# Attention kernel: one PSUM copy moved from VectorE to ScalarE, and two instructions reordered on VectorE and GpSimd

## The chip, the core and the metric

The kernel runs on one core of one Trainium2 chip. The time is device microseconds of one execution; lower is better. The engines are called PE (TensorE, matmuls), DVE (VectorE), ACT (ScalarE), POOL (GpSimd) and SP (SyncE, whose queue issues the DMAs here).

## The reference

The input x has shape (64, 128, 128, 64) in float32: 8192 rows of 128 positions with 64 channels. Each row is a sequence with one attention head over its 128 positions.

```
xn = (x - moving_mean) * rsqrt(moving_var + 0.001) * gamma + beta
q, k, v = xn @ Wq + bq, xn @ Wk + bk, xn @ Wv + bv
attn = softmax(q @ k^T / 8)          # per row, 128 x 128
out  = xn + (attn @ v) @ Wo + bo
```

## The kernel before

At the start the normalisation and the biases are folded into the weights. What is left per row is: g = Wg x^T (Wg joins Wq and Wk), scores = x g, a softmax whose bias per position is a sum over x times a weight row plus the row maximum, u = (probs x)^T, o = u^T Wo' (Wo' joins Wv and Wo), a division by the sum of the exponentials, and the addition of the scaled x.

The 8192 rows are worked on in 1024 groups of 8. All matmuls are float32; PE runs each as two passes, apart from the transposes, which take one. Every engine runs a software pipeline of its own, a function `step(r, t, peeled)` for step t, in which each piece of work belongs to group t plus or minus an offset. The order of the lines in `step` is the order in the engine's queue, and semaphores (in rings of four) tie the engines together. Steps at the start and the end are written out, and between them a loop runs over blocks of 8 steps.

The order within step t is:

- PE: scores(t) (L496), u(t-2) (L507), transposes of the first four probability tiles of t-1 (L483), g(t+1) (L523), the first of four output matmuls of t-2 (L531), transposes of the second four tiles of t-1 (L483), the other three output matmuls of t-2 (L542). The two halves of the transposes use the same PSUM tile `probsT_ps`. L531 waits for `u_kept`, the signal of DVE's uT copy; L483 of the second half waits for the last exponential and for the copy of the first half.
- DVE: attn(t-3) (L396), row maximum(t) (L402), uT(t-2) (L411), top sum(t) (L418), negated top(t) (L421), constant(t+1) (L427), the transpose xT(t+2) (L435), the second-half copy probsT(t-1) (L443), the reciprocal of the sums(t-2) (L448).
- ACT: the first-half copy probsT(t-1) (L308), exponential 0 of t (L294), the copy g(t+1) (L316), exponentials 1 to 7 of t (L294).
- POOL: x_weighted(t+2) (L256), y(t-3) (L265), x_scaled_rows(t+2) (L272).
- SP: four loads of x_quads(t+4) (L205), the load of x_in(t+4) (L194), the store of y(t-3) (L212), which waits for POOL's y.

The top sum needs the maximum, and the negated top needs the top sum; both signals come from DVE itself. x_scaled_rows reads what x_weighted wrote, on POOL itself. The exponentials of t wait for the negated top; u(t-1), at the next step, waits for the second-half copy.

Of the kernel before, what the change touches and what calls it, by code (L numbers as in the profile page):

```python
# [6 lines left out]
ALU = mybir.AluOpType  # L7
ACT = mybir.ActivationFunctionType
# [3 lines left out]
GROUP = 8  # L12
# [5 lines left out]
def build(nc: bass.Bass, x, gamma, beta, mean, var, wq, bq, wk, bk, wv, bv, wo, bo, out):  # L18
    B, H, W, C = x.shape
# [11 lines left out]
    with ExitStack() as ctx:  # L31
# [106 lines left out]
        def uses(r, n):  # L138
            k = n // SEMS + 1
            return 2 * r + k if isinstance(r, int) else r.uses[k]  # L140
# [16 lines left out]
        def parts(n):  # L157
            return n % SEMS

        probsT_rows = probsT_ps[:].rearrange("p (s w) -> p s w", s=HALF)  # L160

        block = ctx.enter_context(nc.Block())

        def pipeline(eng, step, dma=False):
# [9 lines left out]
        def exists(r, n, peeled):  # L174
            return not peeled or 0 <= group(r, n) < N
# [59 lines left out]
        @block.gpsimd  # L235
        def _(pool):
            nc.gpsimd.memset(ident[:], 0.0).then_inc(pool_const, 1)
            nc.gpsimd.memset(w_g[:], 0.0).then_inc(pool_const, 1)
            nc.gpsimd.memset(w_o[:], 0.0).then_inc(pool_const, 1)
            pool.wait_ge(pool_const, POOL_CONSTS)  # L240
            nc.gpsimd.affine_select(out=ident[:], in_=ident[:], compare_op=ALU.not_equal, fill=1.0, base=0,
                                    pattern=[[-1, 128]], channel_multiplier=1).then_inc(pool_const, 1)

            weights_b = row_weights[:, None, :, :].broadcast_to([128, GROUP, 2, C])
            bias_b = out_bias[:, None, :].broadcast_to([128, GROUP, C])
            pool.wait_ge(dve_setup, DVE_READY)

            def step(r, t, peeled):
                n = t + 2
                if exists(r, n, peeled):  # L250
                    s = parts(n)
                    pool.wait_ge(x_loaded[n % 8], load_uses(r, n))
                    if exists(r, n - 2, peeled):
                        pool.wait_ge(const_found[parts(n - 2)], uses(r, n - 2))
                        pool.wait_ge(x_scaled[parts(n - 2)], uses(r, n - 2))
                    nc.gpsimd.tensor_tensor(x_weighted[:, n % 2, :, 0:2 * C].rearrange("p s (h c) -> p s h c", h=2), x_in[:, n % 8, :, None, :].broadcast_to([128, GROUP, 2, C]),  # L256
                                            weights_b, ALU.mult).then_inc(x_weighed[s], 1)
                n = t - 3
                if exists(r, n, peeled):
                    s = parts(n)  # L260
                    pool.wait_ge(attn_kept[s], uses(r, n))
                    pool.wait_ge(x_scaled[s], uses(r, n))
                    if exists(r, n - 4, peeled):
                        pool.wait_ge(y_stored[s], dma_uses(r, n - 4))
                    nc.gpsimd.tensor_tensor(y[:, s], attn[:, s], x_scaled_rows[:, n % 8], ALU.add).then_inc(y_found[s], 1)  # L265
                n = t + 2
                if exists(r, n, peeled):
                    s = parts(n)
                    pool.wait_ge(x_weighed[s], uses(r, n))
                    if exists(r, n - 8, peeled):  # L270
                        pool.wait_ge(y_found[s], uses(r, n - 8))
                    nc.gpsimd.tensor_tensor(x_scaled_rows[:, n % 8], x_weighted[:, n % 2, :, 0:C], bias_b,  # L272
                                            ALU.add).then_inc(x_scaled[s], 1)

            pipeline(pool, step, dma=True)

        @block.scalar
        def _(act):
            act.wait_ge(dve_setup, ROW_VAR)
            nc.scalar.activation(col_tmp[:, 1:2], col_tmp[:, 0:1], ACT.Sqrt).then_inc(act_setup, 1)  # L280
            nc.scalar.activation(row_tmp[:, 1, :], row_tmp[:, 0, :], ACT.Sqrt).then_inc(act_setup, 1)

            def exponentials(r, n, peeled, rows):
                if not exists(r, n, peeled):
# [16 lines left out]
            def step(r, t, peeled):  # L301
                n = t - 1
                if exists(r, n, peeled):
                    s = parts(n)
                    act.wait_ge(probsT_a_made[s], uses(r, n))
                    if exists(r, n - 2, peeled):
                        act.wait_ge(u_made[parts(n - 2)], uses(r, n - 2))
                    nc.scalar.activation(probsT[:, n % 2, 0:HALF, :], probsT_rows, ACT.Copy).then_inc(probsT_a_kept[s], 1)  # L308
                exponentials(r, t, peeled, range(0, 1))
                n = t + 1  # L310
                if exists(r, n, peeled):
                    s = parts(n)
                    act.wait_ge(g_made[s], uses(r, n))
                    if exists(r, n - 4, peeled):
                        act.wait_ge(scores_made[s], uses(r, n - 4))
                    nc.scalar.activation(g[:, s].rearrange("p k w -> p (k w)"), g_ps[:],  # L316
                                         ACT.Identity, bias=g_bias[:, 0:1]).then_inc(g_kept[s], 1)
                exponentials(r, t, peeled, range(1, 2))
                exponentials(r, t, peeled, range(2, GROUP))

            act.wait_ge(dve_setup, DVE_READY)
# [3 lines left out]
        def _(dve):  # L325
# [62 lines left out]
            def step(r, t, peeled):  # L388
# [10 lines left out]
                if exists(r, n, peeled):  # L399
# [2 lines left out]
                    nc.vector.tensor_reduce(row_stat[:, s, :, ROW_MAX].rearrange("p (h k) -> p h k", h=2),  # L402
                                            score_ps[n % 2][:].rearrange("p h (k w) -> p h k w", k=PAIRS),
                                            AX_X, ALU.max).then_inc(max_found[s], 1)
                n = t - 2
                if exists(r, n, peeled):
                    s = parts(n)
                    dve.wait_ge(u_made[s], uses(r, n))
                    if exists(r, n - 2, peeled):
                        dve.wait_ge(o_made[parts(n - 2)], uses(r, n - 2))  # L410
                    nc.vector.tensor_copy(uT[:, n % 2], u_ps[:].rearrange("p (k w) -> p k w", k=PAIRS)) \  # L411
                        .then_inc(u_kept[s], 1)
                n = t
                if exists(r, n, peeled):
                    s = parts(n)
# [4 lines left out]
                    dve.wait_ge(top_found[s], uses(r, n))  # L420
                    nc.vector.tensor_reduce(neg_top[:, s, :], row_stat[:, s, :, ROW_CONST:NEG_SUM + 1], AX_X,  # L421
                                            ALU.add).then_inc(neg_top_found[s], 1)
                n = t + 1
                if exists(r, n, peeled):
                    s = parts(n)
# [4 lines left out]
                if exists(r, n, peeled):  # L430
                    s = parts(n)
                    dve.wait_ge(quads_loaded[s], quad_uses(r, n))
                    if exists(r, n - 4, peeled):
                        dve.wait_ge(scores_made[s], uses(r, n - 4))
                    nc.vector.transpose(xT[:, s].rearrange("p k w -> p (k w)"),  # L435
                                        x_quads[:, s].rearrange("p k w -> p (k w)")).then_inc(xT_kept[s], 1)
                n = t - 1
                if exists(r, n, peeled):
                    s = parts(n)
                    dve.wait_ge(probsT_b_made[s], uses(r, n))  # L440
                    if exists(r, n - 2, peeled):
                        dve.wait_ge(u_made[parts(n - 2)], uses(r, n - 2))
                    nc.vector.tensor_copy(probsT[:, n % 2, HALF:GROUP, :], probsT_rows).then_inc(probsT_b_kept[s], 1)  # L443
                n = t - 2
                if exists(r, n, peeled):
                    s = parts(n)
# [120 lines left out]
```

## Time and profile before

| | us |
|---|---|
| median of 3 runs | 5053.68 (5053.56 to 5053.89) |
| the profiled execution | 5053.89 |
| its span, first to last instruction | 5052.1 |
| PE busy | 5019.6 |
| POOL busy | 4859.6 |
| DVE busy | 4779.7 |
| ACT busy | 4119.9 |

The span is that of the profiled execution. Busy is the time in which at least one instruction of the engine was open. Matmuls are pipelined and the ends of their records are modelled, so neighbouring records overlap; starts are the safer reading. In a timeline an instruction may also start before the record of the one ahead on its engine has ended. A row with a count (x4) merges neighbouring instructions of one kind, and its duration is that of all of them.

### The profile page before, as it was taken

Reading aid. Unit: us, or ns where it says so; the run is one execution under the profiler, and the core shown is the slowest. Engines: PE = TensorE matmul, PEld = TensorE weight load, DVE = VectorE, ACT = ScalarE, POOL = GpSimd, SP = SyncE. Lnnn points to the kernel's source line nnn. Section 1 sums busy time; section 2 is a strip of 40 time slices with the busy share of each in tenths; the row PEclk is TensorE's granted clock in tenths of the full one; section 3 lists DMA queues with packets and bytes.
Section 4 is the critical chain, followed back from the end, with each engine's and each line's share of the span. In section 5 each row is a group of like instructions: output and inputs, shape, how many; then the busy total and the mean of one; then the engine's idle time right before and its main releaser. Section 6 shows DMA issues by size and latency. Waiting matters only on the chain.

```text
span 5052.1 us, 172721 instructions
## 1 busy us (share of the span) xinstructions
PE 5019.6 (99%) x51224; PEld 4098.7 (81%) x51224; DVE 4779.7 (95%) x9250; ACT 4119.9 (82%) x18436; POOL 4859.6 (96%) x3080
## 2 busy tenths in 40 slices
PE   7999999999999999999999999999999999999999
PEld 6888888888888888888888888888888888888887
DVE  7999999999999999999999999999999999999998
ACT  6888888888888888888888888888888888888887
POOL 7999999999999999999999999999999999999998
PEclk9999999999999999999999999999999999999999
DMA  6888888888888888888888888888888888888886
GB/s 134 162 161 161 161 161 161 161 161 160 162 160 161 161 161 161 161 161 161 161 161 161 160 161 161 161 160 161 160 161 161 161 161 161 161 161 161 161 161 136
DMA packets 4294235, 806.26 MB, mean 160 GB/s; under 512 B 4294208, under 2 KB 4294208, under 8 KB 4294208
## 3 DMA queue, kind: packets, MB, share of 16 engines
q1 hardware_dynamic: 4294208, 805.93, 82.2%
q8 instruction: 13, 0.21, 0.0%
q14 instruction: 14, 0.11, 0.0%
HBM read 537.10 MB, written 268.44 MB: 159 GB/s over the span
## 4 chain that ended last, share of the span: by engine, by line
PE 99%; issue 0%; DVE 0%; POOL 0%; SPq 0%; DMA 0%; ACT 0%; POOLq 0%; DVEq 0%; ACTq 0%
PE score_ps L496 22%; PE probsT_ps L483 21%; PE u_ps L507 21%; PE g_ps L523 17%; PE o_ps L542 13%; PE o_ps L531 4%; POOL y L265 0%; DMA bias_col<-in_L_conv_bv 0%; PE u_ps L472 0%; SPq L182 0%; SPq L180 0%; SPq L184 0%; ACT g L316 0%; POOL x_weighted L256 0%; POOLq L31 0%
## 5 line engine op out<-in xcount | busy, mean ns | idle before, releaser
L294 ACT ACTIVATE probs<-score_ps,neg_top 128x128 f32<-128x128 f32 x8192 | 2900.1, 385 | 2.6 <-DVE neg_top L421 2.5
L256 POOL TENSOR_TENSOR x_weighted<-x_in,row_weights 128x1024 f32<-128x1024 f32 x1024 | 2426.2, 2369 | 174.7 <-POOL x_scaled_rows L272 76.6
L294 ACT ACTIVATION_READ_ACCUMULATOR probs<-score_ps,neg_top 128x1 f32 x8192 | 1834.8, 224 | 0.0
L402 DVE TENSOR_REDUCE row_stat<-score_ps 128x8 f32<-128x1024 f32 x1024 | 1255.3, 1226 | 160.0 <-PE score_ps L496 150.8
L308 ACT ACTIVATE probsT<-probsT_ps 128x512 f32<-128x512 f32 x1024 | 614.7, 600 | 890.9 <-PE probsT_ps L483 890.9
L265 POOL TENSOR_TENSOR y<-attn,x_scaled_rows 128x512 f32<-128x512 f32 x1024 | 1307.3, 1277 | 13.5 <-DVE attn L396 13.5
L483 PE MATMUL probsT_ps<-ident,probs 128*128 128x128 f32 x8192 | 1286.9, 280 | 0.1
L272 POOL TENSOR_TENSOR x_scaled_rows<-x_weighted,out_bias 128x512 f32<-128x512 f32 x1024 | 1222.6, 1194 | 0.4
L496 PE MATMUL score_ps<-xT,g 64*128 64x128 f32 x16384 | 1191.7, 285 | 2.0 <-ACT g L316 2.0
L507 PE MATMUL u_ps<-probsT,x_in 128*64 128x128 f32 x16384 | 1120.5, 279 | 0.2
L496 PEld LDWEIGHTS score_ps<-xT,g 64*128 64x128 f32 x16384 | 995.4, 187 | 128.4 <-ACT g L316 5.4
L483 PEld LDWEIGHTS probsT_ps<-ident,probs 128*128 128x128 f32 x8192 | 911.6, 141 | 176.9 <-issue 176.8
L523 PE MATMUL g_ps<-xT,w_g 128*128 128x512 f32 x2048 | 1051.1, 595 | 2.9 <-DVE xT L435 2.9
L507 PEld LDWEIGHTS u_ps<-probsT,x_in 128*64 128x64 f32 x16384 | 873.3, 136 | 124.4 <-DVE probsT L443 0.6
L542 PE MATMUL o_ps<-w_o,uT 128*128 128x128 f32 x6144 | 853.3, 275 | 0.0
L531 PEld LDWEIGHTS o_ps<-w_o,uT 128*128 128x128 f32 x2048 | 384.9, 188 | 494.0 <-DVE uT L411 287.4
L542 PEld LDWEIGHTS o_ps<-w_o,uT 128*128 128x128 f32 x6144 | 766.6, 192 | 0.0
L396 DVE TENSOR_TENSOR attn<-o_ps,inv_sum 128x512 f32<-128x512 f32 x1024 | 707.4, 691 | 47.7 <-issue 1.2
L435 DVE STREAM_TRANSPOSE xT<-x_quads 128x512 f32<-128x512 f32 x1024 | 718.4, 702 | 0.0
L316 ACT ACTIVATE g<-g_ps,g_bias 128x512 f32<-128x512 f32 x1024 | 696.8, 680 | 16.3 <-PE g_ps L523 16.3
L427 DVE TENSOR_REDUCE row_stat<-x_weighted 128x8 f32<-128x520 f32 x1024 | 702.1, 686 | 1.7 <-POOL x_weighted L256 1.7
L411 DVE COPY uT<-u_ps 128x512 f32<-128x512 f32 x1024 | 696.3, 680 | 0.7 <-PE u_ps L507 0.7
(66 smaller groups left out, 1915.9 us busy)
## 6 DMA issues: line engine op xcount, KB each, us to landing
x_quads<-in_x SPq DMA_DIRECT2D x4096, 64.0 KB, 2.2
x_in<-in_x SPq DMA_DIRECT2D x1024, 256.0 KB, 2.9
out<-y SPq DMA_DIRECT2D x1024, 256.0 KB, 2.7
norm_row<-in_L_conv_gamma SPq DMA_DIRECT2D x1, 32.0 KB, 3.7
norm_row<-in_L_conv_beta SPq DMA_DIRECT2D x1, 32.0 KB, 3.8
norm_row<-in_L_conv_moving_mean SPq DMA_DIRECT2D x1, 32.0 KB, 4.3
norm_row<-in_L_conv_moving_var SPq DMA_DIRECT2D x1, 32.0 KB, 4.4
norm_row<-in_L_conv_bo SPq DMA_DIRECT2D x1, 32.0 KB, 4.3
```

Source lines behind the costliest of these rows:

```text
L256: nc.gpsimd.tensor_tensor(x_weighted[:, n % 2, :, 0:2 * C].rearrange("p s (h c) -> p s h c", h=2), x_in[:, n % 8, :, None, :].broadcast_to ...
L265: nc.gpsimd.tensor_tensor(y[:, s], attn[:, s], x_scaled_rows[:, n % 8], ALU.add).then_inc(y_found[s], 1)
L272: nc.gpsimd.tensor_tensor(x_scaled_rows[:, n % 8], x_weighted[:, n % 2, :, 0:C], bias_b, ALU.add).then_inc(x_scaled[s], 1)
L294: last = nc.scalar.activation(probs[:, n % 2, q, :], score_ps[n % 2][:, q // PAIRS, q % PAIRS * W:(q % PAIRS + 1) * W], ACT.Exp, bias=neg_ ...
L396: nc.vector.tensor_tensor(attn[:, s], o_rows, inv_sum[:, s, :, None].broadcast_to([128, GROUP, C]), ALU.mult).then_inc(attn_kept[s], 1)
L402: nc.vector.tensor_reduce(row_stat[:, s, :, ROW_MAX].rearrange("p (h k) -> p h k", h=2), score_ps[n % 2][:].rearrange("p h (k w) -> p h k ...
L435: nc.vector.transpose(xT[:, s].rearrange("p k w -> p (k w)"), x_quads[:, s].rearrange("p k w -> p (k w)")).then_inc(xT_kept[s], 1)
L483: last = nc.tensor.transpose(probsT_ps[:, (q - first) * W:(q - first + 1) * W], probs[:, n % 2, q, :], ident[:])
L496: last = nc.tensor.matmul(score_ps[n % 2][:, h, k * W:(k + 1) * W], g[half, s, k, :], xT[half, s, k, :], start=True, stop=True)
L507: last = nc.tensor.matmul(u_ps[h * C:(h + 1) * C, k * W:(k + 1) * W], x_in[:, n % 8, PAIRS * h + k, :], probsT[:, n % 2, PAIRS * h + k, :] ...
L523: nc.tensor.matmul(g_ps[:], w_g_all, xT[:, s].rearrange("p k w -> p (k w)"), start=True, stop=True).then_inc(g_made[s], 1)
L542: last = nc.tensor.matmul(o_pairs[:, :, k, :], uT[:, n % 2, k, :], w_o_all, start=True, stop=True)
```

## The change

The copy of the second-half transposes (L443 before) leaves DVE's step and becomes an activation with the Copy function on ACT, between exponential 1 and exponential 2 of the same step. It no longer waits for u of two groups earlier, since the first-half copy on the same engine has waited for that. On DVE the uT copy moves from behind the maximum to behind the negated top. On POOL x_scaled_rows(t+2) moves ahead of y(t-3). The definition of `probsT_rows` moves into ACT's block.

```diff
--- before.py
+++ after.py
@@ -157,8 +157,6 @@
         def parts(n):
             return n % SEMS
 
-        probsT_rows = probsT_ps[:].rearrange("p (s w) -> p s w", s=HALF)
-
         block = ctx.enter_context(nc.Block())
 
         def pipeline(eng, step, dma=False):
@@ -255,6 +253,11 @@
                         pool.wait_ge(x_scaled[parts(n - 2)], uses(r, n - 2))
                     nc.gpsimd.tensor_tensor(x_weighted[:, n % 2, :, 0:2 * C].rearrange("p s (h c) -> p s h c", h=2), x_in[:, n % 8, :, None, :].broadcast_to([128, GROUP, 2, C]),
                                             weights_b, ALU.mult).then_inc(x_weighed[s], 1)
+                    pool.wait_ge(x_weighed[s], uses(r, n))
+                    if exists(r, n - 8, peeled):
+                        pool.wait_ge(y_found[s], uses(r, n - 8))
+                    nc.gpsimd.tensor_tensor(x_scaled_rows[:, n % 8], x_weighted[:, n % 2, :, 0:C], bias_b,
+                                            ALU.add).then_inc(x_scaled[s], 1)
                 n = t - 3
                 if exists(r, n, peeled):
                     s = parts(n)
@@ -263,14 +266,6 @@
                     if exists(r, n - 4, peeled):
                         pool.wait_ge(y_stored[s], dma_uses(r, n - 4))
                     nc.gpsimd.tensor_tensor(y[:, s], attn[:, s], x_scaled_rows[:, n % 8], ALU.add).then_inc(y_found[s], 1)
-                n = t + 2
-                if exists(r, n, peeled):
-                    s = parts(n)
-                    pool.wait_ge(x_weighed[s], uses(r, n))
-                    if exists(r, n - 8, peeled):
-                        pool.wait_ge(y_found[s], uses(r, n - 8))
-                    nc.gpsimd.tensor_tensor(x_scaled_rows[:, n % 8], x_weighted[:, n % 2, :, 0:C], bias_b,
-                                            ALU.add).then_inc(x_scaled[s], 1)
 
             pipeline(pool, step, dma=True)
 
@@ -279,6 +274,8 @@
             act.wait_ge(dve_setup, ROW_VAR)
             nc.scalar.activation(col_tmp[:, 1:2], col_tmp[:, 0:1], ACT.Sqrt).then_inc(act_setup, 1)
             nc.scalar.activation(row_tmp[:, 1, :], row_tmp[:, 0, :], ACT.Sqrt).then_inc(act_setup, 1)
+
+            probsT_rows = probsT_ps[:].rearrange("p (s w) -> p s w", s=HALF)
 
             def exponentials(r, n, peeled, rows):
                 if not exists(r, n, peeled):
@@ -316,6 +313,11 @@
                     nc.scalar.activation(g[:, s].rearrange("p k w -> p (k w)"), g_ps[:],
                                          ACT.Identity, bias=g_bias[:, 0:1]).then_inc(g_kept[s], 1)
                 exponentials(r, t, peeled, range(1, 2))
+                n = t - 1
+                if exists(r, n, peeled):
+                    s = parts(n)
+                    act.wait_ge(probsT_b_made[s], uses(r, n))
+                    nc.scalar.activation(probsT[:, n % 2, HALF:GROUP, :], probsT_rows, ACT.Copy).then_inc(probsT_b_kept[s], 1)
                 exponentials(r, t, peeled, range(2, GROUP))
 
             act.wait_ge(dve_setup, DVE_READY)
@@ -402,14 +404,6 @@
                     nc.vector.tensor_reduce(row_stat[:, s, :, ROW_MAX].rearrange("p (h k) -> p h k", h=2),
                                             score_ps[n % 2][:].rearrange("p h (k w) -> p h k w", k=PAIRS),
                                             AX_X, ALU.max).then_inc(max_found[s], 1)
-                n = t - 2
-                if exists(r, n, peeled):
-                    s = parts(n)
-                    dve.wait_ge(u_made[s], uses(r, n))
-                    if exists(r, n - 2, peeled):
-                        dve.wait_ge(o_made[parts(n - 2)], uses(r, n - 2))
-                    nc.vector.tensor_copy(uT[:, n % 2], u_ps[:].rearrange("p (k w) -> p k w", k=PAIRS)) \
-                        .then_inc(u_kept[s], 1)
                 n = t
                 if exists(r, n, peeled):
                     s = parts(n)
@@ -420,6 +414,14 @@
                     dve.wait_ge(top_found[s], uses(r, n))
                     nc.vector.tensor_reduce(neg_top[:, s, :], row_stat[:, s, :, ROW_CONST:NEG_SUM + 1], AX_X,
                                             ALU.add).then_inc(neg_top_found[s], 1)
+                n = t - 2
+                if exists(r, n, peeled):
+                    s = parts(n)
+                    dve.wait_ge(u_made[s], uses(r, n))
+                    if exists(r, n - 2, peeled):
+                        dve.wait_ge(o_made[parts(n - 2)], uses(r, n - 2))
+                    nc.vector.tensor_copy(uT[:, n % 2], u_ps[:].rearrange("p (k w) -> p k w", k=PAIRS)) \
+                        .then_inc(u_kept[s], 1)
                 n = t + 1
                 if exists(r, n, peeled):
                     s = parts(n)
@@ -434,13 +436,6 @@
                         dve.wait_ge(scores_made[s], uses(r, n - 4))
                     nc.vector.transpose(xT[:, s].rearrange("p k w -> p (k w)"),
                                         x_quads[:, s].rearrange("p k w -> p (k w)")).then_inc(xT_kept[s], 1)
-                n = t - 1
-                if exists(r, n, peeled):
-                    s = parts(n)
-                    dve.wait_ge(probsT_b_made[s], uses(r, n))
-                    if exists(r, n - 2, peeled):
-                        dve.wait_ge(u_made[parts(n - 2)], uses(r, n - 2))
-                    nc.vector.tensor_copy(probsT[:, n % 2, HALF:GROUP, :], probsT_rows).then_inc(probsT_b_kept[s], 1)
                 n = t - 2
                 if exists(r, n, peeled):
                     s = parts(n)
```

## Rows read from the trace of the kernel before

**Rows 1.** The page: busy time (part 1) and the chain that ended last (part 4).

```profile
PE 5019.6 (99%) x51224; PEld 4098.7 (81%) x51224; DVE 4779.7 (95%) x9250; ACT 4119.9 (82%) x18436; POOL 4859.6 (96%) x3080
...
PE 99%; issue 0%; DVE 0%; POOL 0%; SPq 0%; DMA 0%; ACT 0%; POOLq 0%; DVEq 0%; ACTq 0%
```

**Rows 2.** The chain of waits, whole span: total us, times, longest us.

```profile
PEld o_ps L531 <- DVE uT L411: 287.4, 1024, 1.0
...
DVE row_stat L402 <- PE score_ps L496: 150.8, 899, 2.1
...
SPq L212 <- POOL y L265: 1427.4, 1023, 4.5
```

**Rows 3.** Timeline of DVE in one steady group: start us, duration us, instruction, idle before.

```profile
2502.63 1.23 DVE L402 TENSOR_REDUCE row_stat<-score_ps 128x8 f32<-128x1024 f32 x1 [0.16 <-PE score_ps L496]
2503.77 0.68 DVE L411 COPY uT<-u_ps 128x512 f32<-128x512 f32 x1
...
2504.56 0.17 DVE L421 TENSOR_REDUCE neg_top<-row_stat 128x8 f32<-128x16 f32 x1
2504.65 0.69 DVE L427 TENSOR_REDUCE row_stat<-x_weighted 128x8 f32<-128x520 f32 x1
...
2507.52 1.23 DVE L402 TENSOR_REDUCE row_stat<-score_ps 128x8 f32<-128x1024 f32 x1 [0.16 <-PE score_ps L496]
```

**Rows 4.** Timeline of PE and its weight loads in the same group.

```profile
2504.50 0.19 PEld L531 LDWEIGHTS o_ps<-w_o,uT 128*128 128x128 f32 x1 [0.28 <-DVE uT L411]
...
2504.89 0.38 PE L531 MATMUL o_ps<-w_o,uT 128*128 128x128 f32 x2
...
2505.11 0.60 PE L483 MATMUL probsT_ps<-ident,probs 128*128 128x128 f32 x4
...
2506.31 1.16 PE L496 MATMUL score_ps<-xT,g 64*128 64x128 f32 x16
```

**Rows 5.** Timeline of DVE in the first group.

```profile
33.02 1.23 DVE L402 TENSOR_REDUCE row_stat<-score_ps 128x8 f32<-128x1024 f32 x1 [2.12 <-PE score_ps L496]
34.28 0.17 DVE L418 TENSOR_REDUCE row_stat<-row_stat 128x8 f32<-128x16 f32 x1
34.49 0.17 DVE L421 TENSOR_REDUCE neg_top<-row_stat 128x8 f32<-128x16 f32 x1
```

**Rows 6.** Timeline of DVE, ACT, PE and weight loads in the last groups.

```profile
5037.36 0.68 DVE L411 COPY uT<-u_ps 128x512 f32<-128x512 f32 x1
5037.82 0.60 ACT L308 ACTIVATE probsT<-probsT_ps 128x512 f32<-128x512 f32 x1 [0.87 <-PE probsT_ps L483]
...
5038.10 0.30 PEld L531 LDWEIGHTS o_ps<-w_o,uT 128*128 128x128 f32 x2 [0.55 <-DVE uT L411]
...
5038.56 0.63 PE L483 MATMUL probsT_ps<-ident,probs 128*128 128x128 f32 x4
...
5045.74 0.30 PEld L531 LDWEIGHTS o_ps<-w_o,uT 128*128 128x128 f32 x2 [1.03 <-DVE uT L411]
...
5046.06 0.83 PE L542 MATMUL o_ps<-w_o,uT 128*128 128x128 f32 x6
```

**Rows 7.** Timeline of POOL in the first groups.

```profile
27.20 2.35 POOL L256 TENSOR_TENSOR x_weighted<-x_in,row_weights 128x1024 f32<-128x1024 f32 x1 [25.44 <-DVE x_weighted L383]
29.63 1.19 POOL L272 TENSOR_TENSOR x_scaled_rows<-x_weighted,out_bias 128x512 f32<-128x512 f32 x1
30.77 2.36 POOL L256 TENSOR_TENSOR x_weighted<-x_in,row_weights 128x1024 f32<-128x1024 f32 x1
...
47.58 1.27 POOL L265 TENSOR_TENSOR y<-attn,x_scaled_rows 128x512 f32<-128x512 f32 x1
48.81 1.18 POOL L272 TENSOR_TENSOR x_scaled_rows<-x_weighted,out_bias 128x512 f32<-128x512 f32 x1
```

**Rows 8.** ACT: first-half copy (page, part 5), and third exponential (timeline, same group).

```profile
L308 ACT ACTIVATE probsT<-probsT_ps 128x512 f32<-128x512 f32 x1024 | 614.7, 600 | 890.9 <-PE probsT_ps L483 890.9
...
2506.04 0.37 ACT L294 ACTIVATE probs<-score_ps,neg_top 128x128 f32<-128x128 f32 x1
```

## The prediction, made before the change was run

> **What bounds the kernel now.** I read the page first. TensorE (PE) is busy for 99% of the span and the chain of work that ended last lies on PE for 99% too, while VectorE (DVE) has 95%, POOL 96% and ScalarE (ACT) 82% [rows 1]. So three engines are nearly full, and the page alone doesn't say which of them has room. Next I read the chain of waits over the whole span [rows 2]. The reader is to see three things in it. DVE waits for the score matmuls in nearly every group, 150.8 us in all, so DVE is paced by PE and not the other way round. PE's weight load for the first output matmul (L531) waits for DVE's uT copy in every one of the 1024 groups, 287.4 us or 0.28 us a group, but the PE matmuls themselves have no such wait, since that load runs while another matmul is busy. And SyncE's queue waits 1427.4 us for POOL's y, 1.4 us a group, so that queue has room. Then one group of the steady part, by engine: the row maximum starts at 2502.63 and again at 2507.52 [rows 3], a period of 4.89 us. 1024 such periods are 5007 us; the rest of the 5052.1 us is setup, the first and the last groups. In this period PE's matmul records follow each other without a gap: the period is PE's own work.
>
> The question is thus which of the edits stays inside 4.89 us. The queue position that matters is that 0.28 us: it says that uT is already the last thing to arrive before L531, and how much later it may be.
>
> **Part 1, DVE: the uT copy goes behind the two small sums.** Before, DVE ran maximum, uT, top sum, negated top. From start to start, maximum to uT is 1.14 us and uT takes 0.68 us [rows 3], so uT is ready 1.82 us after the maximum has started. After the change the order is maximum, top sum, negated top, uT. The top sum waits for the maximum that stands just ahead of it. Before, the uT copy lay in between and hid that; in the very first groups nothing lay in between, and there the top sum starts 1.26 us after the maximum and the negated top 0.21 us after that [rows 5]. The instruction behind the negated top starts 0.09 us after it [rows 3]. So uT starts at 1.26 + 0.21 + 0.09 = 1.56 us and is ready at 1.56 + 0.68 = 2.24 us: 0.42 us later than before.
>
> Who waits: the PE weight load L531, and queued behind it on PE everything else of the group: transposes of the second half (L483), the other output matmuls (L542), the next group's scores (L496). Now the load starts 0.05 us after uT ended (2504.45 to 2504.50), and its matmul 0.39 us later, at 2504.89, when g's matmul lets it in [rows 4]. With uT 0.42 us later the load would start at 2504.92, after the moment at which its matmul could have run. What an L531 costs whose weights come late, the last groups show, where PE has nothing else to do [rows 6]: the load starts 0.06 us after uT's end (5037.36 + 0.68 to 5038.10), and the next PE matmul starts 0.32 us after the load (5045.74 to 5046.06), against 0.22 us from L531's matmul to the next one in the steady part (2504.89 to 2505.11) [rows 4].
>
> The new loop, from maximum to maximum: uT ready 2.24, load 0.06, load to next PE work 0.32; from that work to the next scores 1.20 (2505.11 to 2506.31) [rows 4]; from the start of the scores to the maximum 1.21 (2506.31 to 2507.52) [rows 3, 4]. The sum is 5.03 us, 0.14 us over 4.89. The same from the other side: the load could start as late as 2505.11 - 0.32 = 2504.79 without moving the next PE work, so 0.29 us of uT's 0.42 us are free and 0.13 us are not. The rows are rounded to 0.01 us each; I take 0.13 us and a period of 5.02 us.
>
> The Trainium skill, page "TensorE: Matmul & The Clock Gate", section "Step-by-step: what each phase is for", says that weight loads are pulled ahead of running matmuls but matmuls keep program order. This trace agrees as far as it goes: the load stands 0.39 us ahead of its matmul, and nothing behind L531 can fill the hole. By a freer reading, in which g's matmul (whose record is still open when L531's starts) hides a load that comes at 2504.92, the sum would be some 0.10 us smaller.
>
> Bounds of this part. Below: the late load costs nothing of its own (0.22 instead of 0.32 us), which leaves 0.03 us a group. Above: in another of the last groups the next PE work, which there are the transposes as in the steady part, starts only 0.46 us after the load (5038.10 to 5038.56) [rows 6], which gives 0.27 us a group. I take 0.13 us, because the transposes of that upper row also wait for ACT's first-half copy, which had only just ended there (5037.82 + 0.60 = 5038.42), while in the steady part g's matmul stands between that copy's source and the load and gives it time; the row with 0.32 us is the same load without that second wait.
>
> **Part 2, the second-half probsT copy goes from DVE to ACT.** DVE loses one copy per group, which lies after everything that counted in part 1 (after the negated top, the constant sum and the transpose), so what DVE gains is idle time ahead of the attn product and the next maximum: the maximum waits for the scores anyway. Gain on the path: 0. ACT gains one more copy of 512 elements from the same tile; the first-half copy takes 600 ns and ACT idles 890.9 us before it, 0.87 us a group [rows 8]. 0.87 - 0.60 leaves 0.27 us at least, so ACT stays inside the period; with the longer period there is more. The copy stands between the second and third exponential. ACT reaches that place at 2506.04 [rows 8]. The transposes that it reads start, moved by part 1, at about 2505.11 + 0.12 = 2505.23, and last 0.60 us [rows 4], so they are over at about 2505.83, ahead of ACT. Should ACT wait 0.1 us there all the same, its idle time of 0.27 us takes it. The exponentials 2 to 7 end 0.60 us later, still ahead of ACT's next first-half copy, which waits for the first-half transposes; those need only exponentials 0 to 3, and the second half's transposes and the scores two groups on come after that copy. The reader of the copied half, u of the next step, starts behind the scores, at 2507.5, when the copy (2506.04 + 0.60) has been over for 0.8 us. Cost: 0, hidden by ACT's idle time; without that cover it would be at most 0.60 us a group.
>
> **Part 3, POOL: x_scaled goes ahead of y.** It now waits for the x_weighted that stands just before it. The first groups, which have no y yet, show this very order [rows 7]: x_weighted to x_scaled 2.43 us from start to start (27.20 to 29.63), x_scaled to the next instruction 1.14 us (29.63 to 30.77), and y to the next 1.23 us (47.58 to 48.81). The sum is 4.80 us: inside even the old period, by 0.09 us, and inside the new one by 0.22 us. Cost: 0. Without that cover (the 0.09 us), each further 0.01 us on POOL would be 10 us of the whole.
>
> y ends about 1.2 us later, as x_scaled stands ahead of it. Behind it SyncE's queue holds the store, and behind the store the loads of group t+5. The queue now idles 1.4 us a group for y [rows 2]; it will wait at the same place, and its loads go out about 1.2 us later. By the code they are issued two steps, some 10 us, ahead of their first reader, and in the chain of waits no engine waits for one of them in the steady part, so 1.2 us should not show. The store's own buffer is reused four groups later. Cost: 0.
>
> **Sum.** 0.13 us a group over some 1020 periods is 133 us. The profiled execution took 5053.89 us (span 5052.1 and 1.8 around it), and the median of three runs is 5053.68, so they are alike. 5053.7 + 133 = 5187 us; since the first and last groups lose less than a steady one, I say 5185 us, 2.6% slower.
>
> **The rivals.**
> - *Late weights cost more* (the upper row of part 1): 0.27 us a group, 5330 us. For it: it is the row with the same neighbours. Against: it contains the wait for ACT's copy.
> - *Late weights are nearly free*: 0.03 us a group, 5085 us. For it: g's matmul record reaches past the start of L531's. Against: the rows of the last group.
> - *No change*: uT's lateness stays covered. This needs the load to start by 2505.11 - 0.32 = 2504.79, that is uT late by no more than 0.29 us; it decides from there. It would need the wait and the two sums to cost 0.13 us less in the steady part than in the first groups. Time 5054 us.
> - *Faster*: PE's full record is only an overlapped record, DVE or POOL is the true bound, and taking 0.6 us off DVE lets all move up until POOL's 4.80 us binds: 0.09 us a group less, 5054 - 92 = 4962 us. It decides from the point at which uT's chain is under 4.89 us. For it: DVE's and POOL's 95% and 96% [rows 1]. Against: DVE waits for PE's scores and not the reverse, and PE's matmuls have no wait in the chain of waits [rows 2]. The Trainium skill, page "Perfetto Trace Analysis", section "Identifying the Most-Contended Engine", says to judge TensorE by its weight loads' busy share (81% here) and not by that of its matmuls, and the other engines by occupancy. By that rule POOL and DVE come first, and the offload would help; the waits of this trace speak against it.
> - *POOL's own wait costs more between y and the loads than in the first groups*: it binds from 5.02 us on, so it must grow by 0.22 us; at 0.3 us more it would be 5.10 us, 5270 us.
>
> **How the numbers follow.** The forecast (0.08 to 0.18 us a group, 5135 to 5238 us) has 0.77; dearer weights or POOL 0.08; nearly free weights 0.07; no change 0.04; faster 0.04. The range reaches a little to both sides: 5110 to 5255 us. About 0.2% can be told from no change here. Slower by over that: 0.77 + 0.08 + 0.07 = 0.92; same 0.04; faster 0.04.
>
> **What would show it.** The L531 weight load waits for uT by 0.4 us or more and the L531 matmul, which had no wait, now has one in all groups; the maximum comes every 5.02 us; uT starts 1.56 us after it. DVE and POOL busy shares fall; ACT idles some 0.4 us before its first copy of a group, and hardly before the second. POOL shows a gap of some 0.08 us between x_weighted and x_scaled and waits before x_weighted. I am wrong if the period is still 4.89 us with uT at 1.56 us (then late weights are hidden), or if PE waits elsewhere: for probsT at u, or for g at the scores.

## The result: 2.65% slower, and the profile after

The changed kernel takes 5187.75 us (median of 5 runs, 5186.89 to 5188.87) against 5053.76 us before (5 runs). The ratio is 1.0265, with a 95% interval of 1.0250 to 1.0279. That is 134 us more, 0.131 us for each of the 1023 periods between the 1024 groups. The forecast was 5185 us and 0.13 us a group.

The page of the changed kernel, part 1:

```profile
PE 5154.0 (99%) x51224; PEld 4019.4 (77%) x51224; DVE 4268.8 (82%) x8226; ACT 4587.1 (88%) x19460; POOL 4901.7 (94%) x3080
```

Beside [rows 1]: DVE has lost 511 us of busy time and ACT has gained 467 us: that is the moved copy. PE is open for 99% of the span as before, and the number of its matmuls is the same; the weight loads' share has fallen, from 81% to 77%. PE's busy time is 134.4 us longer (5154.0 against 5019.6 us), so all the lost time lies inside matmul records that stay open. A busy share of the matmuls alone wouldn't show where it is.

The chain of waits shows it. (Lines are numbered anew: L531 is now L526, L483 is L478, L496 is L491, uT's L411 is L423. Columns: total us, times, longest us.)

```profile
PEld o_ps L526 <- DVE uT L423: 709.6, 1024, 1.0
ACT probsT L305 <- PE probsT_ps L478: 559.3, 1022, 0.8
...
DVE row_stat L404 <- PE score_ps L491: 354.2, 1024, 2.1
...
PE o_ps L526 <- DVE uT L423: 1.9, 4, 0.8
```

The weight load of the first output matmul waits 709.6 us for uT, against 287.4 us in [rows 2]: 0.69 us a group in place of 0.28. The matmul of that line has 1.9 us of wait, in 4 groups only. DVE waits for the scores in each group now, 0.35 us, as it has less to do. Of SyncE's own queue the chain of waits says:

```profile
SPq L210 <- POOL y L268: 1562.9, 1024, 5.8
```

That is 1.53 us a group for POOL's y, in place of 1.39 us: the longer period, and no more.

One steady group of the changed kernel, all engines (start us, duration us, instruction, idle before). These are the rows that answer to [rows 3, 4, 7, 8]:

```profile
2503.53 1.23 DVE L404 TENSOR_REDUCE row_stat<-score_ps 128x8 f32<-128x1024 f32 x1 [0.35 <-PE score_ps L491]
...
2503.93 1.20 POOL L259 TENSOR_TENSOR x_scaled_rows<-x_weighted,out_bias 128x512 f32<-128x512 f32 x1
...
2504.79 0.17 DVE L412 TENSOR_REDUCE row_stat<-row_stat 128x8 f32<-128x16 f32 x1
...
2504.93 1.02 PE L518 MATMUL g_ps<-xT,w_g 128*128 128x512 f32 x2
2505.00 0.17 DVE L415 TENSOR_REDUCE neg_top<-row_stat 128x8 f32<-128x16 f32 x1
2505.09 0.68 DVE L423 COPY uT<-u_ps 128x512 f32<-128x512 f32 x1
2505.09 1.27 POOL L268 TENSOR_TENSOR y<-attn,x_scaled_rows 128x512 f32<-128x512 f32 x1
2505.13 0.60 ACT L305 ACTIVATE probsT<-probsT_ps 128x512 f32<-128x512 f32 x1 [0.54 <-PE probsT_ps L478]
...
2505.82 0.30 PEld L526 LDWEIGHTS o_ps<-w_o,uT 128*128 128x128 f32 x2 [0.69 <-DVE uT L423]
2505.82 0.49 PE L526 MATMUL o_ps<-w_o,uT 128*128 128x128 f32 x2
...
2506.15 0.60 PE L478 MATMUL probsT_ps<-ident,probs 128*128 128x128 f32 x4
...
2506.51 2.36 POOL L254 TENSOR_TENSOR x_weighted<-x_in,row_weights 128x1024 f32<-128x1024 f32 x1
...
2507.35 1.16 PE L491 MATMUL score_ps<-xT,g 64*128 64x128 f32 x16
...
2508.56 1.23 DVE L404 TENSOR_REDUCE row_stat<-score_ps 128x8 f32<-128x1024 f32 x1 [0.35 <-PE score_ps L491]
```

The reader is to follow one loop in it. The maximum starts at 2503.53, the top sum 1.26 us later, the negated top after another 0.21, uT after another 0.09: 1.56 us from the maximum. uT is over at 2505.77, the load starts at 2505.82, the next PE work (the second-half transposes, L478) at 2506.15, the scores at 2507.35, the next maximum at 2508.56. The period is 5.03 us. POOL, with x_scaled at 2503.93, y 1.16 us later and the next x_weighted at 2506.51, has 0.15 us of room behind y (2505.09 + 1.27 to 2506.51). In [rows 4] the load stood 0.39 us ahead of its matmul; here both start together, at 2505.82. The record of g's matmul still reads as open until 2505.95, which is why the profile books no wait on the matmul.

### The profile page after: what moved, and what is told of

Its sections match the earlier page's. It is cut to its first block, busy times and chain, and to the rows that moved or that the text cites. A ratio compares the mean times of both kernels' runs of the same rounds, so it can differ in the third digit from the quotient of the medians.

```text
span 5187.0 us, 171699 instructions
## 1 busy us (share of the span) xinstructions
PE 5154.0 (99%) x51224; PEld 4019.4 (77%) x51224; DVE 4268.8 (82%) x8226; ACT 4587.1 (88%) x19460; POOL 4901.7 (94%) x3080
## 4 chain that ended last, share of the span: by engine, by line
PE 99%; issue 0%; DVE 0%; POOL 0%; SPq 0%; DMA 0%; ACT 0%; POOLq 0%; DVEq 0%; ACTq 0%
PE score_ps L491 22%; PE probsT_ps L478 20%; PE u_ps L502 20%; PE g_ps L518 17%; PE o_ps L537 13%; PE o_ps L526 7%; POOL y L268 0%; DMA bias_col<-in_L_conv_bv 0%; PE u_ps L467 0%; DVE row_stat L404 0%; SPq L180 0%; POOL x_weighted L254 0%; SPq L178 0%; SPq L182 0%; ACT g L313 0%
## 5 line engine op out<-in xcount | busy, mean ns | idle before, releaser
L478 PE MATMUL probsT_ps<-ident,probs 128*128 128x128 f32 x8192 | 1287.3, 280 | 0.3 <-ACT probsT L305 0.3
L491 PE MATMUL score_ps<-xT,g 64*128 64x128 f32 x16384 | 1191.9, 285 | 2.0 <-ACT g L313 2.0
L305 ACT ACTIVATE probsT<-probsT_ps 128x512 f32<-128x512 f32 x1024 | 611.8, 597 | 559.3 <-PE probsT_ps L478 559.3
L491 PEld LDWEIGHTS score_ps<-xT,g 64*128 64x128 f32 x16384 | 995.9, 188 | 128.1 <-ACT g L313 5.4
L478 PEld LDWEIGHTS probsT_ps<-ident,probs 128*128 128x128 f32 x8192 | 911.1, 141 | 176.7 <-issue 176.7
L526 PEld LDWEIGHTS o_ps<-w_o,uT 128*128 128x128 f32 x2048 | 304.9, 188 | 709.6 <-DVE uT L423 709.6
L537 PEld LDWEIGHTS o_ps<-w_o,uT 128*128 128x128 f32 x6144 | 766.9, 192 | 0.0
L423 DVE COPY uT<-u_ps 128x512 f32<-128x512 f32 x1024 | 699.2, 683 | 1.0 <-PE u_ps L502 0.7
```

Source lines behind the costliest of these rows:

```text
L478: last = nc.tensor.transpose(probsT_ps[:, (q - first) * W:(q - first + 1) * W], probs[:, n % 2, q, :], ident[:])
L491: last = nc.tensor.matmul(score_ps[n % 2][:, h, k * W:(k + 1) * W], g[half, s, k, :], xT[half, s, k, :], start=True, stop=True)
L537: last = nc.tensor.matmul(o_pairs[:, :, k, :], uT[:, n % 2, k, :], w_o_all, start=True, stop=True)
```

## The experiments

All are timed beside the kernel before on the same chip (5053.4 to 5053.6 us there). Where a diff names queue entries in words, it is a sketch of the order and not code. Lines have other numbers in each kernel; L531 in the text is always the first output matmul.

**uT alone.** The kernel before with its uT copy moved behind the two sums, and nothing else.

```diff
@@ VectorE, step
-  uT copy of t-2
   top sum of t
   negated top of t
+  uT copy of t-2
```

> The kernel before with part 1 alone: on VectorE the uT copy behind the two small sums; the second-half copy stays on VectorE and POOL keeps its order. Theory (the late weight load of L531 is the whole loss): the period is 5.02 to 5.03 us and the time that of the changed kernel, 5188 us, within 10 us. Rival (the loss comes from ScalarE's extra copy or from POOL's own wait): 5054 us. Rival (each part has its share): between, some 5080 to 5160 us.

Measured: 5186.79 us, ratio 1.0263 (1.0246 to 1.0280). The whole loss comes with this one edit. In its chain of waits the load of L531 waits 707.4 us, against 709.6 us in the changed kernel:

```profile
PEld o_ps L531 <- DVE uT L421: 707.4, 1024, 1.0
```

**All but uT.** The changed kernel with uT directly behind the maximum again.

```diff
@@ VectorE, step
+  uT copy of t-2
   top sum of t
   negated top of t
-  uT copy of t-2
```

> The changed kernel with part 1 alone undone: uT directly behind the maximum again; ScalarE makes both copies and POOL has the new order. Theory: uT ready 1.82 us after the maximum's start, the load of L531 inside g's matmul, period 4.89 us, 5054 us within 10 us. Rival (parts 2 and 3 cost something): 5100 to 5188 us. Rival (VectorE or POOL was a bound and is relieved): down to 4962 us.

Measured: 5053.46 us, ratio 1.0000 (0.9990 to 1.0010). Parts 2 and 3 cost nothing and bring nothing, though DVE is down to 83% busy there. The two kernels together split the change: part 1 has all of the loss.

**Part 3 alone.** The kernel before with x_scaled ahead of y on POOL.

```diff
@@ GpSimd, step
   x_weighted of t+2
+  x_scaled of t+2
   y of t-3
-  x_scaled of t+2
```

> The kernel before with part 3 alone: x_scaled ahead of y on POOL. Theory: POOL needs 2.43 + 1.14 + 1.23 = 4.80 us a group, under 4.89: 5054 us within 10 us, a gap of some 0.08 us between x_weighted and x_scaled in every group, SyncE's store 1.2 us later and no wait for a load. Rival (POOL's own wait binds when PE is not slowed): 5070 to 5135 us.

Measured: 5053.60 us, ratio 1.0000 (0.9990 to 1.0010). POOL in a steady group of it (timeline):

```profile
2500.59 2.37 POOL L256 TENSOR_TENSOR x_weighted<-x_in,row_weights 128x1024 f32<-128x1024 f32 x1
2503.04 1.19 POOL L261 TENSOR_TENSOR x_scaled_rows<-x_weighted,out_bias 128x512 f32<-128x512 f32 x1
2504.18 1.27 POOL L270 TENSOR_TENSOR y<-attn,x_scaled_rows 128x512 f32<-128x512 f32 x1
2505.49 2.36 POOL L256 TENSOR_TENSOR x_weighted<-x_in,row_weights 128x1024 f32<-128x1024 f32 x1
```

x_weighted to x_scaled is 2.45 us, then 1.14 us to y, and y ends at 2505.45: 4.86 us, just inside the 4.90 us to the next x_weighted. Back to back with 1.23 us behind y, as in [rows 7], it would be 4.82 us.

**Part 2 alone.** The kernel before with the second-half copy on ScalarE.

```diff
@@ ScalarE, step
   exponential 1 of t
+  second-half copy of t-1
   exponentials 2 to 7 of t
@@ VectorE, step
-  second-half copy of t-1
```

> The kernel before with part 2 alone: the second-half copy on ScalarE, uT and POOL as before. Theory: ScalarE's idle time before its first-half copy falls from 0.87 us by 0.5 to 0.6 us a group, VectorE's wait for the scores or ahead of the attn product grows by as much, the period stays at 4.89 us: 5054 us within 10 us. Rival (relief of the 95% busy VectorE is worth something): down to 4962 us. Rival (ScalarE's queue holds the g copy or the exponentials): over 5064 us.

Measured: 5053.89 us, ratio 1.0001 (0.9991 to 1.0011). What it does is to move idle time from one engine to the other, as its chain of waits shows:

```profile
DVE attn L401 <- DVE inv_sum L446: 392.1, 891, 0.4
ACT probsT L308 <- PE probsT_ps L481: 392.1, 1022, 0.8
DVE row_stat L407 <- PE score_ps L494: 354.4, 1024, 2.1
```

ACT's wait ahead of its first copy has fallen from 890.9 us in [rows 8] to 392.1 us, 0.49 us a group, and DVE waits 392.1 us ahead of its attn product, for which the chain of waits of the kernel before has 1.2 us, and 354.4 in place of 150.8 us ahead of the maximum. PE's load of L531 waits for uT as before, 287.3 us against 287.4 us. The relief of an engine that is 95% busy was worth nothing.

**uT between the sums.** The changed kernel with uT one place earlier.

```diff
@@ VectorE, step
   top sum of t
+  uT copy of t-2
   negated top of t
-  uT copy of t-2
```

> The changed kernel with uT between the two sums: maximum, top sum, uT, negated top. Theory (0.29 us of lateness are free, each further microsecond counts fully): uT starts 1.26 + 0.09 = 1.35 us after the maximum and is ready at 2.03 us, 0.21 us later than before, all of it free: period 4.89 us, 5054 us within 10 us; the L531 load waits for uT some 0.49 us a group and no PE matmul moves. Rival (any separation of the maximum and uT costs its own length, there is no free window): 0.21 us a group, 5268 us, or half the loss of the changed kernel, some 5120 us. The negated top comes later by some 0.02 us than before; if that were the path, 5074 us.

Measured: 5053.45 us, ratio 1.0000 (0.9990 to 1.0010). Timeline of one group:

```profile
2502.13 1.23 DVE L404 TENSOR_REDUCE row_stat<-score_ps 128x8 f32<-128x1024 f32 x1 [0.35 <-PE score_ps L494]
...
2503.48 0.68 DVE L420 COPY uT<-u_ps 128x512 f32<-128x512 f32 x1
...
2504.21 0.37 PEld L529 LDWEIGHTS o_ps<-w_o,uT 128*128 128x128 f32 x2 [0.49 <-DVE uT L420]
...
2504.39 0.38 PE L529 MATMUL o_ps<-w_o,uT 128*128 128x128 f32 x2
```

uT starts 1.35 us after the maximum, 0.21 us later than before. The load starts at 2504.21, its matmul at 2504.39, 2.26 us after the maximum as in [rows 3, 4] (2502.63 to 2504.89). The weight load stands 0.18 us ahead of its matmul, in place of 0.39 us. This lateness is free.

**uT later still.** The changed kernel with uT behind the constant sum too.

```diff
@@ VectorE, step
   negated top of t
-  uT copy of t-2
   constant of t+1
+  uT copy of t-2
```

> The changed kernel with uT one place further down, behind the constant sum. Theory: uT starts another 0.60 us later, 2.16 us after the maximum, 1.02 us later than before; 0.29 us free, the rest counts fully: 0.73 to 0.74 us a group over 4.89, period 5.63 us, 5054 + 1020 x 0.735 = 5804 us, within 20 us. From the changed kernel's measured time (5188) plus 0.60 us a group it is 5800 us. Rival (the price is a fixed one for a weight load that is not ahead of its matmul, however late): 5188 us. Rival (the other engines give part of it back, since they have room now): some 5500 us.

Measured: 5799.73 us, ratio 1.1478 (1.1459 to 1.1497), 4 us from the 5804 us of the expectation. Timeline of one group:

```profile
2503.56 1.23 DVE L404 TENSOR_REDUCE row_stat<-score_ps 128x8 f32<-128x1024 f32 x1 [0.25 <-PE score_ps L491]
...
2505.72 0.68 DVE L429 COPY uT<-u_ps 128x512 f32<-128x512 f32 x1
...
2506.45 0.30 PEld L526 LDWEIGHTS o_ps<-w_o,uT 128*128 128x128 f32 x2 [1.29 <-DVE uT L429]
2506.45 0.49 PE L526 MATMUL o_ps<-w_o,uT 128*128 128x128 f32 x2 [0.46 <-DVE uT L429]
...
2506.77 0.60 PE L478 MATMUL probsT_ps<-ident,probs 128*128 128x128 f32 x4
```

uT starts 2.16 us after the maximum, and from the load to the next PE work it is 0.32 us, however long PE has been waiting. Here the profile does book a wait on the matmul, 0.46 us.

**Four small copies ahead of uT.** The kernel of "All but uT" (uT early) with this ahead of the uT copy, into a tile that nobody reads:

```diff
+                    for i in range(4):
+                        nc.vector.tensor_copy(delay[:, i, :], ident[:, 0:8])
                     nc.vector.tensor_copy(uT[:, n % 2], ...)
```

> The changed kernel with uT directly behind the maximum again (5053 us), and four copies of 128 x 8 elements into a tile that nobody reads put between the maximum and uT. It computes the same. Small VectorE instructions without a wait stand 0.06 to 0.10 us apart from start to start (0.09 from the negated top to its successor), so uT should be 0.24 to 0.40 us later. Theory: the time follows from the lateness L that the profile shows, 5053 + 1020 x (L - 0.29) us where L is over 0.29, and 5053 below: up to 5165 us, 5125 us at 0.36. Rival (it is not the lateness but the wait of the top sum for the maximum, or the sums' place ahead of uT): 5053 us at any such L, as those stand here as before. Rival (no free window): 5053 + 1020 x L, 5300 us and more.

Measured: 6758.3 us, ratio 1.3374 (1.3352 to 1.3397). The lateness was meant to be 0.24 to 0.40 us and came out at 1.94 us. Two of the four copies, cut out of DVE's timeline, and the uT copy (the maximum ahead of them starts at 2501.69):

```profile
2502.83 0.73 DVE L415 COPY delay<-ident 128x8 f32<-128x8 f32 x1
...
2503.55 1.24 DVE L415 COPY delay<-ident 128x8 f32<-128x8 f32 x1
...
2504.77 0.68 DVE L416 COPY uT<-u_ps 128x512 f32<-128x512 f32 x1
```

And POOL's timeline beside them:

```profile
2502.35 1.18 POOL L260 TENSOR_TENSOR x_scaled_rows<-x_weighted,out_bias 128x512 f32<-128x512 f32 x1
2503.49 1.26 POOL L269 TENSOR_TENSOR y<-attn,x_scaled_rows 128x512 f32<-128x512 f32 x1
```

A copy of 8 elements per partition, 0.16 us in the median, lasts 0.73 us (until 2503.56) beside an x_scaled that ends at 2503.53, and the next but one 1.24 us (until 2504.79) beside a y that ends at 2504.75. The other two of the four start as the one ahead of them ends, and are short. So the expected lateness was wrong by a factor of about five, and the time is far outside the 5165 us given as the most. But the relation holds between the lateness that the profile shows and the time: 1.94 - 0.29 = 1.65 us a group, times 1023 is 1688 us, and 1705 us were measured. With no free window it would be 1.94 us times 1023, 1985 us.

**The same four copies from PSUM.**

```diff
-                        nc.vector.tensor_copy(delay[:, i, :], ident[:, 0:8])
+                        nc.vector.tensor_copy(delay[:, i, :], u_ps[:, 0:8])
```

> As the kernel with four small copies, but they read 128 x 8 elements of the PSUM tile u_ps instead of an SBUF tile. There, each SBUF copy lasted until POOL's running instruction had ended (a copy of 2502.83 to 2503.56 beside an x_scaled that ended at 2503.53, the next to 2504.79 beside a y that ended at 2504.75). Theory: only copies from SBUF to SBUF wait for POOL, so that these four take 0.09 to 0.15 us each from start to start, L is 0.36 to 0.60 us, and the time 5053 + 1020 x (L - 0.29), 5125 to 5370 us. Rival (any small DVE copy behind the maximum costs 0.49 us, or what slowed them was writing the same tile again): 6758 us.

Measured: 5064.84 us, ratio 1.0023 (1.0014 to 1.0033). DVE's timeline:

```profile
2501.22 1.23 DVE L405 TENSOR_REDUCE row_stat<-score_ps 128x8 f32<-128x1024 f32 x1 [0.25 <-PE score_ps L494]
2502.36 0.37 DVE L415 COPY delay<-u_ps 128x8 f32<-128x8 f32 x4
2502.65 0.68 DVE L416 COPY uT<-u_ps 128x512 f32<-128x512 f32 x1
```

Beside them POOL ran an x_scaled:

```profile
2501.92 1.19 POOL L260 TENSOR_TENSOR x_scaled_rows<-x_weighted,out_bias 128x512 f32<-128x512 f32 x1 [0.16 <-POOL x_weighted L255]
2503.06 1.29 POOL L269 TENSOR_TENSOR y<-attn,x_scaled_rows 128x512 f32<-128x512 f32 x1
```

All four take 0.37 us together, 0.29 us from the first's start to uT's, wholly inside that x_scaled. That was less than I had expected (0.36 to 0.60 us), and so was the time (5125 to 5370 us expected); it puts a point on the very end of the free window. The rival that any small copy here is slow, or that writing the same tile again is what slows it, would have given 6758 us and is excluded.

**Four small sums from SBUF.**

```diff
-                        nc.vector.tensor_copy(delay[:, i, :], ident[:, 0:8])
+                        nc.vector.tensor_reduce(delay[:, i, :], ident[:, 0:16].rearrange("p (a b) -> p a b", b=2), AX_X, ALU.add)
```

> As the kernel with four small copies, but each is a sum over pairs, 128 x 16 to 128 x 8 elements from SBUF to SBUF, the form of the kernel's own negated top. Theory: this form stands 0.09 us from its successor and does not wait for POOL, so L is 0.36 us and the time 5053 + 1020 x 0.07 = 5125 us, within 20 us, a point of the line close to where the free 0.29 us end. Rival (any instruction with source and destination in SBUF waits for POOL's running one): over 6500 us. Rival (there is no free window that ends at 0.29 us, the loss of the changed kernel has a step in it): 5188 us or 5053 us.

Measured: 5079.52 us, ratio 1.0053 (1.0036 to 1.0069), below the 5105 to 5145 us that I had given, since the sums stand 0.075 us apart and not 0.09. DVE's timeline:

```profile
2504.27 1.23 DVE L405 TENSOR_REDUCE row_stat<-score_ps 128x8 f32<-128x1024 f32 x1 [0.35 <-PE score_ps L494]
2505.41 0.39 DVE L415 TENSOR_REDUCE delay<-ident 128x8 f32<-128x16 f32 x4
2505.71 0.68 DVE L416 COPY uT<-u_ps 128x512 f32<-128x512 f32 x1
```

uT starts 1.44 to 1.45 us after the maximum: L is 0.30 to 0.31 us.

**The line.** Start of uT after the start of the maximum, less the 1.14 us of before, is L. The cost is the median less that of the kernel before on its chip, over 1023 periods.

| kernel | L, us | cost, us a group | L less cost |
|---|---|---|---|
| all but uT | 0.00 | 0.000 | |
| uT between the sums | 0.21 | 0.000 | |
| four copies from PSUM | 0.29 | 0.011 | 0.28 |
| four small sums | 0.305 | 0.026 | 0.28 |
| uT alone | 0.41 | 0.130 | 0.28 |
| changed kernel | 0.42 | 0.131 | 0.29 |
| uT behind the constant | 1.02 | 0.729 | 0.29 |
| four copies from SBUF | 1.94 | 1.666 | 0.27 |

Nothing up to 0.21 us, and past 0.28 us each microsecond counts in full, over a range of 1.6 us. The forecast had 0.29 us free.

The line also separates uT's lateness from what came with it. In the changed kernel and in the two with uT alone and behind the constant, the two sums stand ahead of uT. In the three kernels with four small instructions they stand behind uT, and the negated top comes late as well: in the one with four sums ACT's exponentials wait 251.5 us for it in all. Both kinds lie on one line, and in these three kernels PE's loads wait for DVE in the steady part at uT alone (585.1, 601.5 and 2281.4 us in all).

**L531 behind the transposes.** The changed kernel, uT still late, but on PE the second-half transposes stand ahead of L531.

```diff
@@ TensorE, step
   g of t+1
-  first output matmul of t-2 (waits for uT)
   second-half transposes of t-1 (wait for ScalarE's first-half copy)
+  first output matmul of t-2 (waits for uT)
   other output matmuls of t-2
```

> The changed kernel, uT still late, but on PE the transposes of the second half stand ahead of L531, so that L531 comes 0.44 us later in PE's order. Theory: uT's lateness is now covered; what counts in its place is that the second-half transposes wait for ScalarE's first-half copy: in the last groups of the kernel before they start 1.43 us after the first-half transposes (5037.13 to 5038.56), against 1.35 us at which PE would be ready (2503.54 to 2504.89), so 0.08 us a group, period 4.97 us, 5135 us, at least 5054 and under 5160. Rival (the loss is VectorE's queue as such, wherever PE takes uT): 5188 us. Rival (ScalarE's copy of the second half is late for u or holds the exponentials): over 5188 us, since the copy's source comes earlier only by 0.1 us and nothing is gained.

Measured: 5168.11 us, ratio 1.0227 (1.0210 to 1.0244), 33 us over the 5135 us expected and outside the bound of 5160 us. The loss shrinks from 134 to 115 us; it doesn't go. PE in one group, with its weight loads and ACT's first-half copy:

```profile
2500.08 0.66 PE L478 MATMUL probsT_ps<-ident,probs 128*128 128x128 f32 x4
...
2500.77 0.60 ACT L305 ACTIVATE probsT<-probsT_ps 128x512 f32<-128x512 f32 x1 [0.52 <-PE probsT_ps L478]
...
2501.48 0.42 PEld L478 LDWEIGHTS probsT_ps<-ident,probs 128*128 128x128 f32 x4 [0.72 <-issue]
2501.51 0.63 PE L478 MATMUL probsT_ps<-ident,probs 128*128 128x128 f32 x4
...
2501.87 0.30 PEld L532 LDWEIGHTS o_ps<-w_o,uT 128*128 128x128 f32 x2
...
2501.98 0.39 PE L532 MATMUL o_ps<-w_o,uT 128*128 128x128 f32 x2
...
2502.96 1.16 PE L491 MATMUL score_ps<-xT,g 64*128 64x128 f32 x16
```

L531's load (L532 in this kernel) no longer waits for uT in the steady part, so the lateness is covered, as the theory has it. The first-half transposes to the second-half ones are 1.43 us, the figure foreseen from the last groups, 0.08 us over what PE would need. That ACT's copy is what they wait for is read from the times, as the profile names no releaser there: they start 0.14 us after its end (2500.77 + 0.60 to 2501.51), as in [rows 6] (5038.42 to 5038.56). What the number missed is the rest: the four transposes take 0.47 us to the next PE work (2501.51 to 2501.98), where it was 0.44 us before (2505.11 to 2505.55). Their weight load starts 0.03 us ahead of them here and 0.11 us ahead before (2505.00); that this lateness is the reason is argued and not shown. 0.08 + 0.03 is 0.11 us a group, and 115 us over 1023 periods is 0.112 us. It tells that place in PE's order decides who may be late, and that each of the two places tried has a late supplier of its own.

## Why the prediction held, and where it missed

*What bounds the kernel.* PE's own work of 4.89 us. The two kernels that relieved DVE without moving uT stayed within 0.3 us of the kernel before, so the rival in which relief of DVE brings 4962 us fell. No kernel with less PE work or with a relieved POOL was run; that PE sets the period rests on its having no steady wait and on the time following uT's lateness. The Trainium skill, page "Perfetto Trace Analysis", section "Identifying the Most-Contended Engine", ranks engines by occupancy, and judges TensorE by MFU (its arithmetic against its peak) and by its weight loads' busy share. By these busy shares (POOL 96%, DVE 95%, TensorE 81%) DVE came ahead of TensorE, and its relief was worth nothing here. The chain of waits pointed the right way.

*Part 1.* uT at 1.56 us after the maximum was read off the first groups and [rows 3], and is 1.56 us. The free part of its lateness (0.29 us forecast) is 0.27 to 0.29 us in six kernels. The load to the next PE work was put at 0.32 us and is 0.33 us; the upper bound, 0.46 us, did contain a wait for ACT's copy, as I had argued: the transposes behind L526 start 0.33 us after the load in the changed kernel, where that copy has ended (2505.13 + 0.60 = 2505.73) before the load. The lower bound, by which the late load costs nothing of its own, is excluded: 0.03 us a group would have been 5085 us.

*Part 2.* No cost, as said. The working was too careful by some: it let ACT's idle time shrink by 0.60 us, the copy's duration, where in the kernel with part 2 alone it shrank by 0.49 us a group. So ACT idles 0.55 us a group in the changed kernel (559.3 us in all) and not the 0.4 us foreseen. Two slips in the working bear on no cost: the transposes are put 0.12 us later where part 1 says 0.13 us, and u of the next step at 2507.5 where it starts at 2507.40.

*Part 3.* No cost, as said; 4.82 us against the 4.80 us worked out. It was a near thing: 0.07 us of cover against the old period.

*What the profile would show.* One sign failed beside ACT's idle time: I had said that L531's matmul, which had no wait, would have one in all groups. It has one in 4 (1.9 us in all), where the kernel before has one in 3 (1.3 us). The wait is only on its weight load, since the record of g's matmul ends 0.13 us after the load starts. With uT later still the wait does appear, 476 us in all in that kernel. The other signs (period, DVE and POOL shares, POOL's gap, idle time before x_weighted) came as forecast.

*The sum.* 133 us by the sum, 131 us in the forecast of 5185 us, 134 us measured. That they agree so closely is luck in the rounding: the loop of rounded rows gave 0.13 or 0.14 us a group, 133 or 143 us.

## What to carry to other kernels

When an instruction is moved down its queue, ask for the one that waits for it, and read from the trace how much later that one may start before the engine behind it has a hole; here 0.29 us of 0.42 us were free and the other 0.13 us came back 1023 times. A wait for one's own predecessor (the top sum's for the maximum) is hidden only by the work that stands in between, so moving that work away cost 0.12 us here before anything else happened (1.26 in place of 1.14 us), and the first groups of this software pipeline showed the bare order already. Relieving DVE, which was 95% busy, brought nothing, as PE didn't wait for the work that was taken off it.

## What the runs showed of the hardware that was not expected

A small DVE copy from SBUF to SBUF that starts beside a running POOL instruction is held until that one ends. With 8 float32 elements per partition it takes 0.16 us in the median of the 4096 copies, but 0.73 and 1.24 us beside POOL's x_scaled and y, and it ends 0.03 to 0.04 us after they do. The same copy from PSUM, and a sum over pairs from SBUF to SBUF, stand 0.07 to 0.08 us apart beside the same POOL work. Four such copies a group cost 1705 us in all, four of the other kinds 11 and 26 us. The Trainium skill, page "SBUF — State Buffer", section "SBUF: two separate sides", says that the port pair shared by VectorE and GpSimd is an exclusive lock, held for the whole instruction by whichever starts first: a GpSimd instruction, or a VectorE instruction in a two-port mode or with two SBUF inputs. The runs agree as far as they go: the copies from SBUF are held as by such a lock (0.73 and 1.24 us), the copies from PSUM and the sums, which have one SBUF input, are not. No run here shows the mode of an instruction, so that the lock is the reason is argued. None of the kernel's own DVE copies in the steady part has source and destination in SBUF, so the change itself has no part in this.
